# Attention products with the values issued one slot later, behind the second unit of the next pair

## What was changed

`products` was issued in slots with m a multiple of 8, which are u = 26, 2, 10 and 18. It is now issued in the slots after those, u = 27, 3, 11 and 19, at the end of the slot as before, so behind the `turn` of the second unit of the next pair. VectorE also waits for the stacking transfers of the batch before, ahead of the second layer's `rrep` write. The other edits leave the order of instructions as it was: the new tables are empty or hold the same numbers, and `there(s)` and `there(e)` are equal to the old conditions in the slots where they are used.

```diff
-    LN2_AT, NORM2_AT, LN2_LAST, NORM2_LAST = (28, 45), (30, 47), (28, 37), (30, 39)
+    LN2_AT, NORM2_AT = (28, 45), (30, 47)
+    OT_LAST, ON_LAST, ONT_LAST, PROJ_LAST = (17, 33), (21, 34), (22, 35), (26, 36)
+    LN2_LAST, NORM2_LAST = (28, 37), (30, 39)
+    PRODUCTS_AT = 1
+    TURN_FIRST, EXP_FIRST, MAX_LATE = (), (), ()
...
                 if there(h):
                     att1(h, att1_through(u - 1), att1_through(u))
-                b, n = unit(m)
-                if b is not None:
+                if b is not None and u not in TURN_FIRST:
                     turn(b, n)
                 pair = m // (2 * H) - 1
-                if m % (2 * H) == 0 and 0 <= pair < B * HALF:
+                if m % (2 * H) == PRODUCTS_AT and 0 <= pair < B * HALF:
                     products(pair // HALF, pair % HALF)
...
             def f1_plus_top(b, n, c):
+                if n == 1 and c == 0:
+                    for h in range(H):
+                        after(dve, s_stack[h], b - 1, 16 * 4)
                 src = filled(f_row[n], b, c)
```

More of the change, by code:

```diff
@@ L58, in build @@
     assert D == P and FK == 2 and NC == 2 and NT == 8 and TC == HALF
-    SHIFT = 26
     AHEAD = 2
     CYCLES = B + 3
+    SHIFT = 26
     XT_AT = 29
@@ L523, in slot @@
                         queries_or_keys(t, 1, wks)
+                if there(e):
+                    for jt in H_AT.get(u, ()):
+                        first_h(e, jt)
                 if there(h):
-                    for jt in H_AT.get(u, ()):
-                        first_h(h, jt)
                     if u == TOP1_AT:
@@ L545, in slot @@
                         turn_links()
-                for b, half in late(m, ON_AT):
+                for b, half in late(m, ON_AT, ON_LAST):
                     heads_out(b, half)
-                for b, half in late(m, ONT_AT):
+                for b, half in late(m, ONT_AT, ONT_LAST):
                     turn_divided(b, half)
-                for b, half in late(m, PROJ_AT):
+                for b, half in late(m, PROJ_AT, PROJ_LAST):
                     projection(b, half)
+                b, n = unit(m)
+                if b is not None and u in TURN_FIRST:
+                    turn(b, n)
                 if there(t):
@@ L809, in slot @@
                     keep_turned(b, n)
+                b, n = unit(m + 1)
+                if b is not None and u in EXP_FIRST:
+                    exponentials(b, n)
                 if there(h):
@@ L832, in slot @@
                     factors(h, 0)
+                if there(s):
+                    for jt in OVER_AT.get(u, ()):
+                        over(s, jt)
                 if there(t):
-                    for jt in OVER_AT.get(u, ()):
-                        over(t, jt)
                     if u in ELU2_AT:
@@ L843, in slot @@
                         high_half(t, 1, bks)
-                for b, half in late(m, OT_AT):
+                for b, half in late(m, OT_AT, OT_LAST):
                     accumulated(b, half)
-                for b, half in late(m, ONT_AT):
+                for b, half in late(m, ONT_AT, ONT_LAST):
                     keep_onT(b, half)
@@ L850, in slot @@
                 b, n = unit(m + 1)
-                if b is not None:
+                if b is not None and u not in EXP_FIRST:
                     exponentials(b, n)
@@ L1116, in slot @@
                 b, n = unit(m + AHEAD)
-                if b is not None:
+                if b is not None and u not in MAX_LATE:
                     row_max(b, n)
@@ L1136, in slot @@
                         gat0_weights(h, k)
-                if there(t):
+                if there(s):
                     for jt in OVER_AT.get(u, ()):
@@ L1140, in slot @@
                             dve.wait_ge(s_mtc.sem, NT)
-                        masked(t, jt)
+                        masked(s, jt)
+                if there(e):
+                    for jt in H_AT.get(u, ()):
+                        keep_h(e, jt)
                 if there(h):
-                    for jt in H_AT.get(u, ()):
-                        keep_h(h, jt)
                     if u == TOP1_AT:
@@ L1180, in slot @@
                     norm2(b, half)
+                b, n = unit(m + AHEAD)
+                if b is not None and u in MAX_LATE:
+                    row_max(b, n)
             for g in range(-1, CYCLES):
```

## The program it belongs to

```python
def _gat(inp, adj_mask, W, a):
    h = inp @ W
    f1, f2 = h @ a[:F_, 0], h @ a[F_:, 0]
    e = leaky_relu(f1[:, :, None] + f2[:, None, :], 0.2)
    if adj_mask is not None: e = where(adj_mask > 0, e, NEG_INF)
    return elu(einsum('bij,bjf->bif', softmax(e, axis=2), h))

def L0(x):                                    # biases left out here
    out = relu(x @ mlp1_w)                    # 128 -> 256
    out = elu(_gat(out, None, W_fc, a_fc)) + out
    out = relu(out @ mlp2_w)                  # 256 -> 128
    return relu(elu(_gat(out, adj, W_hand, a_hand)) + out)

def L1(x):                                    # 4 heads of 32 columns
    q, k, v = heads(x @ wq.T + bq), heads(x @ wk.T + bk), heads(x @ wv.T + bv)
    scores = where(adj == 0, -inf, einsum('bhnd,bhmd->bhnm', q, k) / sqrt(32))
    out = einsum('bhnm,bhmd->bhnd', nan_to_num(softmax(scores)), v)
    return merged(out) @ wo.T + bo

x = _layernorm(x + L0(x))
x = _layernorm(x + L1(x))
```

## Where the time went without the edit

| | |
|---|---|
| median of 3 runs | 1288.68 us (1288.66 to 1292.83) |
| the profiled execution: time, span | 1296.17 us, 1294.4 us |
| granted TensorE clock, mean | 0.969 |
| TensorE matmul busy | 1141.3 us, 88% |
| VectorE busy | 853.3 us, 66% |
| ScalarE busy | 852.3 us, 66% |
| chain that ended last | TensorE 70%, ScalarE 12%, VectorE 10%, issue 6% |
| products with the values (L470) | 128.0 us busy, 2048 matmul records |
| TensorE waits for ScalarE's copy of a turned unit (L456 <- L783) | 53.0 us, 46 times, longest 3.2 |
| TensorE waits for the first normalization (L421 <- L1032) | 3.6 us, 2 times, longest 3.4 |

### One profiled run, no edit

One profiled execution on the slowest core, in us unless ns is written; L12 is line 12 of the kernel. 1 busy time (PEld: TensorE's weight loads), 2 busy tenths in 40 slices (PEclk: granted clock), 3 DMA queues, 4 the chain that ended last, 5 costly groups with the idle time before them and its releaser, 6 DMA issues.

```text
span 1294.4 us, 21883 instructions
## 1 busy us (share of the span) xinstructions
PE 1141.3 (88%) x8330; PEld 884.1 (68%) x8330; DVE 853.3 (66%) x2160; ACT 852.3 (66%) x1329; POOL 49.0 (4%) x40
## 2 busy tenths in 40 slices
PE   6979899998899898998999988998999987888774
PEld 4758678766687677866787666876777765756452
DVE  4866467764877567765787648775778647685452
ACT  1462586666757767666867668577767668677773
POOL 0000000010001000010000100010000100010000
PEclk9999899999999999999999999999999999987896
DMA  5010300010000200002000100002000010001000
GB/s 189 1 33 1 82 1 2 1 47 28 1 26 1 73 2 2 26 5 70 1 26 1 49 26 1 25 2 73 1 1 26 14 45 1 26 11 48 10 1 17
DMA packets 37541, 32.13 MB, mean 25 GB/s; under 512 B 3648, under 2 KB 30272, under 8 KB 37440
## 3 DMA queue, kind: packets, MB, share of 16 engines
q1 hardware_dynamic: 37440, 30.75, 8.6%
HBM read 13.96 MB, written 4.19 MB: 14 GB/s over the span
## 4 chain that ended last, share of the span: by engine, by line
PE 70%; ACT 12%; DVE 10%; issue 6%; DMA 0%; POOL 0%; DVEq 0%; ACTq 0%; SPq 0%; POOLq 0%
PE pturn L456 15%; PE px L354 15%; PE po L470 9%; PE px L402 9%; PE pscore L447 6%; PE px L329 5%; ACT pt L783 4%; DVE sm L1066 3%; PE px L322 2%; PE px L372 2%; DVE pw L959 2%; ACT sm L775 2%; PE px L343 2%; PE px L493 1%; ACT on L800 1%
## 5 line engine op out<-in xcount | busy, mean ns | idle before, releaser
L1066 DVE CUSTOM_DVE_ANT_0 sm<-pscore,mask 128x1024 f32<-128x1024 f32 x256 | 313.3, 1224 | 277.9 <-PE pscore L447 199.3
L783 ACT ACTIVATE pt<-pturn 128x1024 f32<-128x1024 f32 x256 | 260.9, 1019 | 222.9 <-PE pturn L456 222.8
L456 PE MATMUL pturn<-ident,sm 128*128 128x128 f32 x2048 | 279.8, 282 | 55.5 <-ACT pt L783 53.0
L456 PEld LDWEIGHTS pturn<-ident,sm 128*128 128x128 f32 x2048 | 241.1, 145 | 97.6 <-issue 86.2
L775 ACT ACTIVATE sm<-sm,nb 128x1024 f32<-128x1024 f32 x256 | 292.3, 1142 | 0.0
L354 PE MATMUL px<-hx,pw 128*128 128x257 f32 x1024 | 242.8, 383 | 16.2 <-DVE rrep L1047 7.2
L354 PEld LDWEIGHTS px<-hx,pw 128*128 128x128 f32 x1024 | 190.8, 191 | 59.8 <-DVE rrep L1047 9.7
L447 PE MATMUL pscore<-kst,qst 96*128 96x512 f16 x512 | 156.6, 387 | 7.0 <-DVE mx L1066 6.6
L402 PEld LDWEIGHTS px<-h2x,pw 128*128 128x128 f32 x1024 | 125.1, 192 | 13.3 <-DVE pw L959 6.8
L402 PE MATMUL px<-h2x,pw 128*128 128x129 f32 x1024 | 128.0, 276 | 4.4 <-DVE pw L959 3.7
L470 PE MATMUL po<-pt,vs 128*32 128x256 f32 x2048 | 128.0, 406 | 1.2 <-ACT pt L783 1.2
(11 more groups left out here) (129 smaller groups left out, 1150.3 us busy)
## 6 DMA issues: line engine op xcount, KB each, us to landing
el<-in_x SPq DMA_DIRECT2D x8, 512.0 KB, 4.1
pt<-in_adj SPq DMA_DIRECT2D x1, 4096.0 KB, 14.9
xin<-in_x SPq DMA_DIRECT2D x8, 512.0 KB, 4.4
qst<-xin SPq DMA_DIRECT2D x32, 128.0 KB, 2.7
kst<-rrep SPq DMA_DIRECT2D x32, 128.0 KB, 2.6
out_y<-on SPq DMA_DIRECT2D x16, 256.0 KB, 2.2
qst<-xin SPq DMA_DIRECT2D x32, 64.0 KB, 2.2
kst<-rrep SPq DMA_DIRECT2D x32, 64.0 KB, 2.0
```

What stands on the lines that cost most here:

```text
L456: last = nc.tensor.transpose(pturn[:, jt * P:(jt + 1) * P], sm[:, n % NS, jt * P:(jt + 1) * P], ident[:, :])
L783: nc.scalar.activation(pt[:, buffer, tile_of_pair, :], pturn[:, :], ACT.Copy).then_inc(s_kept.sem, 1)
L1066: nc.vector.tensor_tensor_reduce(out=sm[:, n % NS, :], in0=pscore[:, :], in1=mask[:, n // H, :], scale=1.0, scalar=-3.0e38, op0=ALU.add, o ...
```

## Expected

TensorE was taken to set the pace, busy for 88% of the span and holding 70% of the chain. The terms summed as 1288.7 + 22 + 1 = 1311.7, so 1312 us was predicted, range 1299 to 1328.

## Timing with the edit

New time over old: 1.0293, so slower.

The changed kernel took 1329.34 us (median of 4 runs, 1328.29 to 1329.70) against 1290.15 us for the kernel before, measured beside it (median of 4, 1288.66 to 1292.83). The ratio is 1.0293, 95% interval 1.027 to 1.0316, so it is slower by 39 us. The forecast of 1312 us had the direction and too small a size: the measured time lies just above its range of 1299 to 1328 us, and the measured ratio on the 1288.68 us that the forecast started from gives 1326 us, just inside it.

What follows compares the result with a forecast made beforehand.

Steps and rivals of the forecast that it cites:

- The forecast's main term: At u = 19 the transposes of x1 wait 2.8 us for the normalization, once in each of eight batches: 22 us.
- The clock as a side risk: Behind the new 2.8 us gap TensorE's clock may fall, adding up to 2 us per batch, 16 us in all.
- The other three places: At u = 26, 2 and 10 inputs are ready or waits stay; ScalarE's ring block costs a few tenths; 1 us in all.
- ScalarE's backlog might absorb the new wait: TensorE's 3.23 us wait for ScalarE at u = 26 shrinks; if it absorbed all, the time stays at 1288 us.
- The ring of buffers as a rival: ScalarE's ring copy held up behind later products, alike at four places, a quarter of 39 us at u = 18; no chance given.

## Review

### Why the forecast had the direction right and the size too small

The main cause is a wait that the products (the matmuls with the values) used to cover. The four calls of the products per batch, 3.66 us each, moved one slot later. At u = 18 the call ran while VectorE (with GpSimd's power operation ahead of it) normalized x1, which the very next slot transposes on TensorE. Without the call TensorE gets there 2.65 us early and waits in seven batches, 18.6 us more in all than before, and in six of them it then works at the lower clock for a while. Moving only that call made the kernel 2.50% slower; moving the other three, 0.29%; all four, 2.93%. With all four moved but the transposes reading a constant tile, and so freed of the wait, 0.52% was left. That settles it: the order of the products was the same in the last two, and the wait was not.

**The forecast's main term: a new wait of 2.8 us for x1 at u = 19, eight times, 22 us.** Right in kind. Measured it is 2.65 us, and the count was wrong: the first batch's normalization runs before any products exist, and its 3.42 us wait was there before the change. The added waiting is 22.2 - 3.6 = 18.6 us.

**The clock as a side risk.** This is the step that failed. The forecast had seen the clock at 0.51 behind a gap of 3.2 us, and worked out up to 2 us per batch, 16 us in all, but its likeliest time holds nothing for it. It belonged in. In six of the seven batches the clock fell after the new gap. Five of these lost 4.65 us each in slots 18 to 20, the one in which the clock stayed up 3.0 us, so one fall costs about 1.7 us. Filling the gap with 18 otherwise useless transposes per batch took the time from 1329.34 to 1316.33 us although it added work, and the matmuls behind the gap went from 1.91 and 2.77 us back to 1.09 and 1.90 us. In slots 18 to 20 of all cycles the loss fell from 34.9 to 21.6 us, so the clock cost 13.3 us there. Of these 2.4 us are in the last cycle, which has no x1 to wait for: there the slots lost 2.65 us at a granted clock of 0.66 to 0.69, and only 0.25 us at 1.00, with the same order of products, in the kernel freed of the wait. The Trainium skill, "TensorE: Matmul & The Clock Gate", section "Part 1: The HAM clock gate", says that the clock has two levels, that recent activity sets the level, and that the hardware looks at that activity on a time of its own. The traces are in line with that: behind gaps of one and the same 2.65 us the granted clock was 0.51 in one kernel and 1.00 in another.

**The rest at u = 18 to 20.** A smaller part was missed. With the products gone the scores of slot 19 reach VectorE's row maximum too early and wait for it, which makes slot 18 shorter by 3.40 us and not by 3.68, about 0.3 us per batch. In the last batch that has an x1 this wait is 2.28 us. So the 34.9 us of these slots are 18.6 of waiting for x1, 13.3 of clock and 3.0 of the rest, in part this wait.

**The other three places, forecast at 1 us in all.** The sum came out, -6.4 + 6.8 + 0.9 = 1.3 us over the slots around them, but by luck: the forecast had each near nothing, and a gain cancels a loss. At u = 4 the kernel gains 1.35 us per batch: before, TensorE waited 1.10 us there for VectorE's copy of `hx`, and the products in slot 3 now give VectorE the time. At u = 12 it loses 0.4 us per batch waiting for ScalarE's copy of a turned unit.

**ScalarE's backlog might absorb the new wait.** The forecast's way to no loss at all was that TensorE's wait for ScalarE at u = 26 would shrink by what was lost ahead of it. It did not: it is 3.23 us in the same six batches before and after the change. A likely reason, not tested, is that ScalarE is fed by the TensorE work that was itself delayed.

**The ring of buffers as a rival.** The later products also hold up ScalarE, which copies the turned units into the ring of buffers that they read. It was the strongest other reading of the loss, and ScalarE's waits look like it. In the kernel after:

```profile
ACT oT L798 <- PE po L474: 105.7, 16, 8.2
ACT pt L790 <- PE po L474: 60.0, 16, 5.5
```

The second line is new: ScalarE's copy into the ring waits 60.0 us for the products to free a buffer, behind the calls at u = 3 and u = 19 but not at the other two. In the kernel freed of the wait for x1 it still waits 52.8 us there, and the kernel is 0.52% slower than the one before and not 2.93%. ScalarE is busy for 64% only and catches up; this is idle time on an engine that does not set the end there. TensorE's longer wait for ScalarE's copies, 64.3 us in place of 53.0, is no cause either: it is 67.0 us in the kernel freed of the wait for x1, and 66.9 us in the one with the three other calls late, which was 0.29% slower.

**VectorE's added wait.** The change also has VectorE wait for the stacking transfers of the batch before. The trace shows no idle time from it: VectorE's gaps ahead of its writes of `rrep` are as before, and the kernel with the three other calls late holds this edit too.

### What to carry to other kernels

Before a block of work is moved on the engine that sets the time, read what the other engines do under it and which instruction behind it needs their result: the block is then a cover, and moving it costs the wait that it hid, counted only in the iterations that have both. When the move opens a gap on TensorE that is nearly as long as one behind which the same profile shows a low clock (here 2.65 us beside 3.23 us), put the clock's cost into the likeliest sum and not only into the range. A long new wait on an engine with slack, such as the 60 us at the ring here, is no evidence of a loss until a kernel that keeps this wait, and lacks the other suspect, has been timed.

### What was not expected of the hardware

The same gap behind the same work did not always lower the clock. The changed kernel and the one with only the call at u = 18 late can be compared in one batch in the middle of the run, ahead of slot 19. The 12.4 us ahead of the slot's scores hold the same matmuls with the same times, and the gap is 2.65 us in both. Yet the clock fell in the first (transposes 1.91 us) and not in the second (1.06 us). The second kernel paid a part of it elsewhere, where the clock was low for longer behind the 3.23 us wait at u = 26 and one call of the products took 5.35 us, against 4.38 us in the kernel before:

```profile
615.46 1.06 PE L460 MATMUL pturn<-ident,sm 128*128 128x128 f32 x8 [3.23 <-ACT pt L791]
616.45 5.35 PE L474 MATMUL po<-pt,vs 128*32 128x256 f32 x64
```

So the clock's share of such a loss is not a fixed price per gap: slots 18 to 20 of all cycles lost 34.9 us in the first kernel and 26.1 us in the second. Runs of one and the same kernel also spread by 11 us here (1285.98 to 1297.04 us in 19 runs of the kernel before). That the position of the gap in time is the reason was not tested by itself.
